# A long convolution on TensorE: unrolled with a hop of 128 tokens, or looped with operands of every third token

## The chip, the cores and the metric

One Trainium2 chip, one program on all 8 of its cores (two dies of four). The metric is the device time of the slowest core in microseconds, as the median of several runs. The cores share no work after the launch: each computes one of four stretches of one of two sequences, from the inputs to its own part of the output.

## What is computed

The reference is a model of two layers on x of shape (2, 2048, 256). In the kernel every core holds 2048 token positions (its stretch ends at the last of them) of 256 channels. The change touches one step of the second layer, a long convolution with an implicit filter (a Hyena-like operator):

```
u = short_conv3(h @ w_in + b_in)          # 3 * 256 channels, split into x0, x1, v
v = v * x1
y[t] = sum_{s=0}^{1023} k[s] * v[t - s]   # per channel, causal, 1024 taps
y = (y + v * filt_bias) * x0
x = x + ga * (y @ w_out + b_out)
k = (sin-network of 3 layers)(positions) * (decay + 0.05)   # 1024 taps, 256 channels
```

Of y only the last 768 positions are needed (`LOC0` = 1280 to `S` = 2048); they draw on v from `WIN0` = 256 on. All of this is in float32.

## The kernel before, in words

The program is a row of stages, each a block in which the five engines run their own instruction streams, ordered by semaphores; a block ends when all engines have reached its end. Layer 0 (attention and a feed-forward part) takes the first 1157 us, the convolution 1157 to 1432 us, the rest (two local attention layers) the time after that. The stages that the change touches are these.

**setup** (L175). Beside other work the filter's taps are made: `taps` (L198) holds them behind `P - 1` zeros. For each half of the channels ScalarE's `lay_out` (L255) copies nine shifted pieces of 159 values into `spread[:, c, :, lag]` (L259), with the lag as the innermost index, and stores that to the DRAM tensor `kpad` (L262). ScalarE waits for both stores at the end of the setup (L278).

**conv_inputs** (L1396). The tokens from 256 on are worked in four tiles of 448. Per tile TensorE projects (L1440), ScalarE brings the sums from PSUM to `U` (L1476), VectorE computes the short convolution and writes the product v backwards in time into `VB` (L1526). Then a "turn" builds windows of v: TensorE transposes two chunks of 128 channels of 128 tokens of `VB` (L1457), two windows a turn, into one of two PSUM banks, and ScalarE copies each window to a column of `R` (L1485), `R[p, channel, j]` being the token that lies p before the newest of window j. There are `NJ` = 56 windows, one every 32 tokens. In the last tile every other turn is copied by VectorE (L1536). The order on TensorE is project(0), project(1), turn(0), project(2), turn(1), project(3), turn(2), turn(3), ScalarE's order is the same. SyncE loads the first four strips (below) meanwhile.

**long_conv** (L1542). For a channel, 32 outputs m (`OW`) times 24 rows i (`NI`) are one product: the stationary operand is 24 columns of `R` (windows), the moving one is a strip of the filter, 32 shifted values for each of 128 partitions, and 9 such products (`LAGS`), each 128 tokens further back, are summed in PSUM. Four channels lie side by side in the four groups of 32 columns of the array (`QUADS`). 256 channels times 9 lags are 2304 matmuls, which appear as 4608 matmul records, since a float32 product is two passes. They are written out one after the other (L1562 to L1570). A strip holds 8 channels: per partition and channel 32 x 9 = 288 neighbouring values of `kpad`, 128 x 8 = 1024 packets of 1152 bytes. There are 32 strips in a ring of four buffers: SyncE loads strip g when TensorE has finished group g - 4 (L1557). A PSUM bank holds 16 sets of 32 columns, that is 8 groups; when it is full ScalarE copies it to SBUF in four pieces and issues four stores to `y_dram` (L1574 to L1584).

**conv_out** (L1590). SyncE loads `y_dram`, then the gate, the projection and the residual follow.

Of the kernel before, what the change touches and what calls it, by code (L numbers as in the profile page):

```python
# [11 lines left out]

# [1 line left out]

# [8 lines left out]
F32 = mybir.dt.float32  # L23
# [8 lines left out]
P = 128  # L32
D = 256
DC = D // P
# [19 lines left out]

FO = 64
UC = 3 * D // P
OW = 32
NI = (S - LOC0) // OW
NJ = (S - WIN0) // OW
TAIL = P - OW  # L60
LAGS = -(-(NT + OW - 1) // P)
JOFF = (LOC0 - WIN0) // OW
GAP = P // OW
QUADS = 4
NX = P + OW - 1
KW = NX * LAGS
NPAD = P * (LAGS - 1) + NX
assert JOFF >= GAP * (LAGS - 1) and NI <= 32 and P - 1 + NT <= NPAD
STRIP = 8
STRIPS = 4  # L70
TWO_PI = 2.0 * np.pi
# [103 lines left out]
def setup(core, H, weights, wm, wm_in):  # L175
# [13 lines left out]
    with ExitStack() as st:  # L189
# [13 lines left out]
        with nc.Block() as block:  # L203
# [41 lines left out]
            @block.scalar  # L245
            def _(act):
                act.dma_start(first[:], io["f_first"]).then_inc(net_in, 16)
                act.wait_ge(c_in, 16)
                nc.scalar.activation(cs[:], cT[:], ACT.Silu).then_inc(c_act, 1)

                def sine(layer):
                    act.wait_ge(arg_s, 6 * (layer + 1))
                    nc.scalar.activation(h[:], arg[:], ACT.Sin).then_inc(sin_s, 1)

                def lay_out(c):  # L255

# [63 lines left out]
            def _(dve):  # L320
# [21 lines left out]
                def decayed(c):  # L342
                    for k in range(2):
                        dve.wait_ge(tap_ps, 2 * c + k + 1)
                        at = slice(P - 1 + k * HT, P - 1 + (k + 1) * HT)
# [1016 lines left out]

def tokens_back(VB, c, tokens):

    return backwards(VB[:, c], S + TAIL - tokens.stop, tokens.stop - tokens.start)


class Strips:
# [3 lines left out]
    def __init__(self, core, st):  # L1372
        self.core = core
        self.n = D // STRIP
        self.buf = [st.enter_context(core.nc.sbuf_tensor(f"strip{k}", [P, STRIP, OW, LAGS], F32)) for k in range(STRIPS)]
# [15 lines left out]
def conv_inputs(core, H, VB, X0, R, W, strips):  # L1391
# [28 lines left out]
    with ExitStack() as st:  # L1420
# [6 lines left out]
        with nc.Block() as block:  # L1427
# [7 lines left out]
            def _(pe):  # L1435
# [57 lines left out]

            @block.vector
            def _(dve):
                nc.vector.memset(VB[:, :, 0:TAIL], 0.0)
# [43 lines left out]
def long_conv(core, R, strips):  # L1540

    nc, PS = core.nc, core.PS
    strip_used, y_ps, y_sb, y_out = (core.sem("lc_" + n) for n in "strip_used y_ps y_sb y_out".split())
    SETS = 512 // OW
    BANKS = D // (QUADS * SETS)
    SPS = STRIP // QUADS
    with ExitStack() as st:
        Y = [st.enter_context(nc.sbuf_tensor(f"lc_Y{k}", [P, SETS, OW], F32)) for k in range(BANKS)]  # L1550
        with nc.Block() as block:

            @block.sync
            def _(sp):
                for g in range(STRIPS, strips.n):
                    sp.wait_ge(strip_used, g - STRIPS + 1)
                    strips.load(sp, g)  # L1557

            @block.tensor
            def _(pe):  # L1560
                for g in range(strips.n):
                    pe.wait_ge(strips.loaded[g % STRIPS], 16 * (g // STRIPS + 1))  # L1562
                    for i in range(SPS):
                        bank, at = divmod(g * SPS + i, SETS)
                        for lag in range(LAGS):
                            j0 = JOFF - GAP * lag
                            for q in range(QUADS):
                                c = i * QUADS + q
                                mm = nc.tensor.matmul(PS[32 * q:32 * q + NI, bank, at * OW:(at + 1) * OW], R[:, g * STRIP + c, j0:j0 + NI],  # L1569
                                                      strips.buf[g % STRIPS][:, c, :, lag], start=(lag == 0), stop=(lag == LAGS - 1))  # L1570
                    mm.then_inc(strip_used, 1)

            @block.scalar
            def _(act):  # L1574
                for bank in range(BANKS):
                    act.wait_ge(strip_used, (bank + 1) * SETS // SPS)
                    for q in range(QUADS):
                        at = slice(32 * q, 32 * q + NI)
                        op = nc.scalar.copy(Y[bank][at].rearrange("m s n -> m (s n)"), PS[at, bank])
                    op.then_inc(y_sb, 1)  # L1580
                    act.wait_ge(y_sb, bank + 1)
                    dst = core.y_dram.rearrange("(s q) (m n) -> q m s n", q=QUADS, n=OW)
                    for q in range(QUADS):
                        act.dma_start(dst[q, :, bank * SETS:(bank + 1) * SETS], Y[bank][32 * q:32 * q + NI]).then_inc(y_out, 16)  # L1584
                act.wait_ge(y_out, 16 * QUADS * BANKS)


def conv_out(core, VB, X0):
# [678 lines left out]
def program(nc, io):  # L2267
    with ExitStack() as stack:
# [25 lines left out]
                ffn0(core, H, W)  # L2294
        with nc.cleanup_on_exit():
            with ExitStack() as st:
                VB = st.enter_context(nc.sbuf_tensor("VB", [P, DC, TAIL + S - WIN0], F32))
# [53 lines left out]
def stretch_constants(k):  # L2351

    end = ENDS[k]
    pad = np.arange(S) < S - end
    window = WIN0 + OW * np.arange(NJ)[None] + P - 1 - np.arange(P)[:, None]
# [96 lines left out]
```

## Time and profile before

| what | us |
|---|---|
| median of 3 runs | 1850.96 |
| the runs | 1841.41, 1850.96, 1857.05 |
| the profiled execution: span of its slowest core (core 1) | 1848.6 |
| the spans of its eight cores | 1828.4 to 1848.6 |
| TensorE busy with matmuls in the span | 1524.4 (82%) |
| VectorE, ScalarE busy | 937.9 (51%), 641.6 (35%) |
| conv_inputs, from its first instruction to its last | 1175 to 1239 |
| long_conv, first to last matmul | 1239.1 to 1407.5 |

The page gives the span, from the first instruction of the program to the last, and no time around it. PE is TensorE's matmuls, PEld its weight loads, DVE VectorE, ACT ScalarE, POOL GpSimd, SP SyncE; a q behind an engine is its sequencer or the DMAs that it issues. A line of the timeline has the start and the length of a run of like instructions, how many there are, and the idle time before them with what ended it; "issue" means that nothing the profile shows was waited for. The granted clock is the share of 2.4 GHz that TensorE had.

### The profile page before, as it was taken

The page shows a single profiled execution, that of the slowest core. Times are in us where ns is not written, and L with a number is a line of the kernel's source. Part 1 is how long each engine was busy: PE and PEld are TensorE (multiplying, and loading weights), DVE is VectorE, ACT ScalarE, POOL GpSimd, SP SyncE. Part 2 cuts the span into 40 slices and gives each one's busy share as a digit, 9 for nine tenths or more (in the row PEclk, how much of TensorE's full clock was granted, in tenths as well). Part 3 has the DMA queues.
Part 4 walks back from the last instruction along what each step waited for, and adds up shares of the span by engine and source line. Part 5 has one row for each costly group of instructions (what it writes and reads, how often), then busy time and mean ns, then how long its engine had stood idle before and what let it go on. Part 6 is the DMA issues. An engine that isn't in the chain of part 4 may idle for free. (4 is left out here: it accounts for less than half of the span.)

```text
span 1848.6 us, 30004 instructions; the slowest of 8 cores (1828.4 to 1848.6 us)
## 1 busy us (share of the span) xinstructions
PE 1524.4 (82%) x12544; PEld 976.7 (53%) x12544; DVE 937.9 (51%) x1802; ACT 641.6 (35%) x1099; POOL 39.7 (2%) x118
## 2 busy tenths in 40 slices
PE   6743999999999777999989999874443689878996
PEld 2611333333332335899978999443442345475556
DVE  5643888888881038643386432760001354355536
ACT  3610656566568422111111110450001345334433
POOL 0200000000000000000000000000000000000000
PEclk9865999999999878999999999986677798789979
DMA  5231001101000021211112110407772200110001
GB/s 166 99 112 61 20 25 39 32 30 37 25 7 7 27 82 46 69 57 46 40 49 70 48 57 12 121 22 224 230 233 59 91 1 1 36 62 1 1 1 59
DMA packets 78527, 111.13 MB, mean 60 GB/s; under 512 B 15420, under 2 KB 64924, under 8 KB 78135
## 3 DMA queue, kind: packets, MB, share of 16 engines
q1 hardware_dynamic: 71762, 106.95, 18.8%
q10 hardware_dynamic: 6630, 2.27, 0.5%
q8 instruction: 99, 1.62, 0.4%
q14 instruction: 36, 0.29, 0.1%
HBM read 97.73 MB, written 11.15 MB: 59 GB/s over the span
## 5 line engine op out<-in xcount | busy, mean ns | idle before, releaser
L921 DVE TENSOR_REDUCE a0s_mx<-PS 128x1 f32<-128x512 f32 (+2 forms) x608 | 342.2, 618 | 93.4 <-PE PS L969 88.3
L944 ACT ACTIVATE a0s_PT<-PS 128x1024 f32<-128x1024 f32 (+7 forms) x384 | 277.6, 761 | 225.6 <-PE PS L986 179.6
L969 PE MATMUL PS<-a0s_KS,a0s_QS 97*128 97x512 bf16 (+2 forms) x608 | 200.6, 373 | 0.6 <-DVE a0s_mx L921 0.4
L986 PE MATMUL PS<-a0s_QS,a0s_KS 100*128 100x512 bf16 (+3 forms) x640 | 172.2, 345 | 29.6 <-DMA a0s_QS<-a0s_mrow 27.9
L1002 PE MATMUL PS<-a0s_PT,a0s_VU 128*17 128x384 f32 (+3 forms) x1856 | 183.2, 416 | 0.0
L1243 PE MATMUL PS<-f_B,f_w_hi 128*128 128x448 f32 x384 | 142.8, 372 | 21.2 <-DVE f_B L501 14.1
L1569 PE MATMUL PS<-strip,R 128*24 128x32 f32 x4608 | 77.5, 241 | 91.9 <-issue 90.9
L1244 PE MATMUL PS<-f_B,f_w_hi 128*128 128x448 f32 x384 | 141.6, 369 | 0.0
L1245 PE MATMUL PS<-f_B,f_w_lo 128*128 128x448 f32 x384 | 141.5, 369 | 0.0
L1284 ACT ACTIVATE f_tmp<-PS,f_sh 128x448 f32<-128x448 f32 x64 | 40.7, 636 | 276.1 <-PE PS L1245 276.1
L1569 PEld LDWEIGHTS PS<-strip,R 128*24 128x24 f32 x4608 | 72.5, 130 | 97.1 <-issue 97.1
L1244 PE MATMUL PS<-f_A,f_w_hi 128*128 128x448 f32 x320 | 117.3, 367 | 0.0
L1243 PE MATMUL PS<-f_A,f_w_hi 128*128 128x448 f32 x320 | 117.3, 367 | 0.0
L1245 PE MATMUL PS<-f_A,f_w_lo 128*128 128x448 f32 x320 | 117.3, 367 | 0.0
L969 PEld LDWEIGHTS PS<-a0s_KS,a0s_QS 97*128 97x128 bf16 x608 | 56.3, 99 | 98.0 <-DVE a0s_mx L921 57.6
L986 PEld LDWEIGHTS PS<-a0s_QS,a0s_KS 100*128 100x128 bf16 x640 | 54.3, 98 | 72.8 <-DMA a0s_QS<-a0s_mrow 28.5
L1615 DVE TENSOR_TENSOR co_gbo<-mod,co_bo 128x2 f32<-128x2 f32 x1 | 0.2, 161 | 179.4 <-DMA co_fb<-in_h_fb 179.4
L1243 PEld LDWEIGHTS PS<-f_B,f_w_hi 128*128 128x128 f32 x384 | 72.7, 189 | 33.1 <-issue 24.4
L1245 PEld LDWEIGHTS PS<-f_B,f_w_lo 128*128 128x128 f32 x384 | 72.7, 189 | 6.5
L1244 PEld LDWEIGHTS PS<-f_B,f_w_hi 128*128 128x128 f32 x384 | 72.7, 189 | 6.4
L1911 ACT ACTIVATE a_P<-PS,a_nb,a_rq 128x256 f32<-128x256 f32 (+1 forms) x80 | 43.6, 549 | 92.0 <-DVE a_nb L1983 92.0
L968 PE MATMUL PS<-mask,lower 128*128 128x128 bf16 x224 | 51.5, 230 | 26.6 <-DMA a0s_QS<-stack_rows 26.4
(255 smaller groups left out, 2323.9 us busy)
## 6 DMA issues: line engine op xcount, KB each, us to landing
strip<-kpad SPq DMA_DIRECT2D x32, 1152.0 KB, 7.1
f_raw<-in_h SPq DMA_DIRECT2D x32, 512.0 KB, 3.4
qk_parts<-a0p_parts SPq DMA_DIRECT2D x24, 256.0 KB, 2.9
f_raw<-in_w SPq DMA_DIRECT2D x16, 256.0 KB, 2.6
a0s_QS<-qk_parts SPq DMA_DIRECT2D x16, 192.0 KB
a0s_KS<-qk_parts SPq DMA_DIRECT2D x16, 192.0 KB
a_wqkv<-in_wqkv SPq DMA_DIRECT2D x2, 1536.0 KB, 10.7
f_w<-in_l_w SPq DMA_DIRECT2D x2, 1364.0 KB
```

The lines of the kernel that those rows point to most:

```text
L921: nc.vector.tensor_reduce(mx[h % 2][:, q, j:j + 1], ps[:, 0:w], AX_X, ALU.max).then_inc(p1_read, 1)
L944: nc.scalar.activation(PT[kt % NPT][:, 1024 * g + lo:1024 * (g + 1)], src[:, lo:1024], ACT.Exp).then_inc(exp_done, 1)
L968: nc.tensor.matmul(ps[:, w - P:w], core.lower[:], core.mask[:, ABOVE], start=True, stop=True)
L969: nc.tensor.matmul(ps[:, 0:w], qs[0:STK, q * P:(q + 1) * P], ks[0:STK, j * T0:j * T0 + w], start=not diag, stop=True, skip_group_check=dia ...
L986: mm = nc.tensor.matmul(ps[:, lo - qc * T0:T0], KS[h % RING][:, kt * P:(kt + 1) * P], QS[h % RING][:, lo:(qc + 1) * T0], start=not diag, s ...
L1002: mm = nc.tensor.matmul(PS[32 * g:32 * g + HD0 + 1, OB, i0 * P:T0], VU[h % RING][:, kt], probs[:, g, i0:], start=(kt == 0), stop=(kt >= ends),
L1243: nc.tensor.matmul(out, w_hi, x_hi[:, k, cols(t)], start=(k == 0), stop=False)
L1244: nc.tensor.matmul(out, w_hi, x_lo[:, k, cols(t)], start=False, stop=False)
L1245: mm = nc.tensor.matmul(out, w_lo, x_hi[:, k, cols(t)], start=False, stop=(k == n_k - 1))
L1284: nc.scalar.activation(tmp[p % TMP][:], PS[:, DENSE_BANK + i % 4, 0:T], ACT.Gelu, scale=sh[:, c.o:c.o + 1]).then_inc(gelu_s, 1)
L1569: mm = nc.tensor.matmul(PS[32 * q:32 * q + NI, bank, at * OW:(at + 1) * OW], R[:, g * STRIP + c, j0:j0 + NI], strips.buf[g % STRIPS][:, c, ...
L1911: op = nc.scalar.activation(Pb[s % 4][:, j, ks], scores(s, ks)[:, j], ACT.Exp, bias=heads(nb, att, s)[:, j:j + 1], scale=heads(rq, att, s) ...
```

## The change

The windows of v now hold every third token (`STRIDE` = 3), so one product spans 384 tokens and three such spans (`LAGS` = 3) cover the filter. The three residues r are three operands: each takes the strip shifted by r. An output row is 64 wide (`OW`), there are 12 rows, and 3 x 3 = 9 products a channel, as before nine. A strip has 66 x 3 = 198 values a partition and channel. There are 72 windows: `newest(j)` names the newest token of each, and the turns of a tile are sorted by it. The spreading of the taps has 3 pieces of 447 values.

TensorE's part is a loop of eight passes over four groups. Since its instructions then name fixed addresses, VectorE copies the eight channels of `R` that a group needs into a ring `Rs` of four; group g writes PSUM bank g % 4; and each group waits for three semaphores (staged, freed, loaded) and clears them. ScalarE empties a bank after every group (four copies of 12 x 128), frees it, and stores after every eighth group.

```diff
-OW = 32
+OW = 64
+STRIDE = 3
+SPAN = STRIDE * P
+LAGS = -(-(NT + OW - 1) // SPAN)
 NI = (S - LOC0) // OW
-NJ = (S - WIN0) // OW
-TAIL = P - OW
-LAGS = -(-(NT + OW - 1) // P)
-JOFF = (LOC0 - WIN0) // OW
-GAP = P // OW
+GAP = SPAN // OW
+NHOP = NI + GAP * (LAGS - 1)
+NJ = STRIDE * NHOP
+OLDEST = S - NI * OW + OW - SPAN * LAGS
-NX = P + OW - 1
+MOVES = OW + STRIDE - 1
+NX = STRIDE * (P - 1) + MOVES
+FRONT = OW - 1
+def newest(j):
+    r, hop = divmod(j, NHOP)
+    return LOC0 + OW * (hop - GAP * (LAGS - 1)) + OW - 1 - r
...
                     for lag in range(LAGS):
-                        op = nc.scalar.copy(spread[:, c, :, lag], taps[:, c, lag * P:lag * P + NX])
+                        op = nc.scalar.copy(spread[:, c, :, lag], taps[:, c, lag * SPAN:lag * SPAN + NX])
...
-        src = bass.AP(self.core.kpad.tensor, g * STRIP * KW, [[LAGS, P], [KW, STRIP], [1, OW * LAGS]])
+        src = bass.AP(self.core.kpad.tensor, g * STRIP * KW, [[STRIDE * LAGS, P], [KW, STRIP], [1, MOVES * LAGS]])
...
-        first = 0 if u == 0 else (u * T - P) // OW + 1
-        last = NJ - 1 if u == WINDOW.n - 1 else ((u + 1) * T - P) // OW
-        turns += [(u, range(j, min(j + 2, last + 1))) for j in range(first, last + 1, 2)]
+        ready = [j for j in range(NJ) if newest(j) < WINDOW.at(u).stop and (u == 0 or newest(j) >= WINDOW.at(u).start)]
+        ready.sort(key=newest)
+        turns += [(u, ready[n:n + 2]) for n in range(0, len(ready), 2)]
...
-                            newest = S + TAIL - (WIN0 + OW * j + P)
+                            first = S - 1 - newest(j)
                             for c in range(DC):
                                 mm = nc.tensor.transpose(PS[:, 6 + n % 2, i * D + c * P:i * D + (c + 1) * P],
-                                                         VB[:, c, newest:newest + P], core.ident[:])
+                                                         VB[:, c, first:first + SPAN - STRIDE + 1:STRIDE], core.ident[:])
...
+            @block.vector
+            def _(dve):
+                for g in range(strips.n):
+                    wait(dve, group_done, g - STRIPS + 1)
+                    nc.vector.tensor_copy(Rs[g % STRIPS][:], R[:, g * STRIP:(g + 1) * STRIP]).then_inc(staged[g % STRIPS], 1)
...
-                for g in range(strips.n):
-                    pe.wait_ge(strips.loaded[g % STRIPS], 16 * (g // STRIPS + 1))
-                    for i in range(SPS):
-                        bank, at = divmod(g * SPS + i, SETS)
-                        for lag in range(LAGS):
-                            j0 = JOFF - GAP * lag
...
+                with pe.Fori(0, strips.n // STRIPS):
+                    for b in range(STRIPS):
+                        pe.wait_ge(staged[b], 1)
+                        pe.sem_clear(staged[b])
+                        pe.wait_ge(freed[b], 1)
+                        pe.sem_clear(freed[b])
+                        pe.wait_ge(strips.loaded[b], 16)
+                        pe.sem_clear(strips.loaded[b])
+                        for i in range(SPS):
+                            for lag, r in itertools.product(range(LAGS), range(STRIDE)):
+                                j0 = r * NHOP + GAP * (LAGS - 1 - lag)
+                                for q in range(QUADS):
+                                    c = i * QUADS + q
+                                    mm = nc.tensor.matmul(PS[32 * q:32 * q + NI, b, i * OW:(i + 1) * OW],
+                                                          Rs[b][:, c, j0:j0 + NI],
+                                                          strips.buf[b][:, c, r:r + OW, lag], start=(lag == 0 and r == 0),
+                                                          stop=(lag == LAGS - 1 and r == STRIDE - 1))
+                        mm.then_inc(group_done, 1)
...
+                for g in range(strips.n):
+                    act.wait_ge(group_done, g + 1)
                     for q in range(QUADS):
+                        rows = slice(32 * q, 32 * q + NI)
+                        op = nc.scalar.copy(Y[rows, g * SPS:(g + 1) * SPS], PS[rows, g % STRIPS, 0:SPS * OW].rearrange("p (s n) -> p s n", n=OW))
+                        if q == QUADS - 1 and g + STRIPS < strips.n:
+                            op.then_inc(freed[g % STRIPS], 1)
+                    if (g + 1) % PER_PART == 0:
+                        part, slots = g // PER_PART, slice((g + 1 - PER_PART) * SPS, (g + 1) * SPS)
+                        act.drain().then_inc(y_sb, 1)
+                        act.wait_ge(y_sb, part + 1)
+                        for q in range(QUADS):
+                            act.dma_start(dst[q, :, slots], Y[32 * q:32 * q + NI, slots]).then_inc(y_out, 16)
```

## Rows read from the trace of the kernel before

**Rows 1.** The page: granted clock and traffic in 40 slices of 46 us.
```profile
PEclk9865999999999878999999999986677798789979
DMA  5231001101000021211112110407772200110001
GB/s 166 99 112 61 20 25 39 32 30 37 25 7 7 27 82 46 69 57 46 40 49 70 48 57 12 121 22 224 230 233 59 91 1 1 36 62 1 1 1 59
```
**Rows 2.** Groups by cost, 1239 to 1414 us: busy, mean ns | idle before, releasers.
```profile
L1569 PE MATMUL PS<-strip,R 128*24 128x32 f32 x4608 | 77.5, 241 | 91.9 <-issue 90.9 <-PEq L1427 1.1
L1579 ACT COPY lc_Y<-PS 24x512 f32<-24x512 f32 x16 | 9.2, 577 | 161.9 <-PE PS L1569 161.7
```
**Rows 3.** Timeline of TensorE in the long convolution: start, us, what.
```profile
1239.10 3.56 PE L1569 MATMUL PS<-strip,R 128*24 128x32 f32 x218 [1.07 <-PEq L1427]
1243.56 2.14 PE L1569 MATMUL PS<-strip,R 128*24 128x32 f32 x128 [0.90 <-issue]
1250.58 2.17 PE L1569 MATMUL PS<-strip,R 128*24 128x32 f32 x128 [4.88 <-issue]
1256.50 2.15 PE L1569 MATMUL PS<-strip,R 128*24 128x32 f32 x128 [3.75 <-issue]
...
1402.97 2.15 PE L1569 MATMUL PS<-strip,R 128*24 128x32 f32 x128 [1.84 <-issue]
1406.71 0.79 PE L1569 MATMUL PS<-strip,R 128*24 128x32 f32 x38 [1.59 <-issue]
```
**Rows 4.** Windows over three bursts: PE and PEld busy, granted clock, DMA share, GB/s.
```profile
1250.58:1252.75 2.17, 2.17 (x128) 2.04 (x128) 0.50 0.83 296
1271.28:1273.42 2.14, 2.14 (x128) 2.00 (x128) 0.81 0.25 64
1402.97:1405.12 2.15, 2.15 (x128) 2.00 (x128) 1.00 0.04 8
```
**Rows 5.** Windows in conv_inputs, line 1440 (448 columns) alone, same columns.
```profile
1175.30:1181.10 5.80, 5.80 (x8) 2.75 (x9) 0.50 0.75 198
1185.30:1191.20 5.90, 5.90 (x16) 2.82 (x16) 1.00 0.95 269
```
**Rows 6.** DMA view of 1239 to 1408 us: queues, then the strips' issues.
```profile
q1 hardware_dynamic: 29120, 33.03, 64.3%
q10 hardware_dynamic: 4752, 0.59, 2.3%
q8 instruction: 35, 0.57, 1.6%
strip<-kpad SPq DMA_DIRECT2D x28, 1152.0 KB, 7.0
```
**Rows 7.** Window over the first four strip loads: PE, PEld, DVE, ACT, POOL, clock, DMA.
```profile
1176.20:1195.80 19.60, 17.24 (x52) 8.74 (x50) 14.51 (x30) 8.76 (x16) 0.00 (x0) 0.87 0.86 241
```
**Rows 8.** Timeline of ScalarE in conv_inputs: the windows of R.
```profile
1192.01 5.67 ACT L1485 ACTIVATE R<-PS,ci_valid 128x256 f32<-128x256 f32 x11
...
1206.31 7.16 ACT L1485 ACTIVATE R<-PS,ci_valid 128x256 f32<-128x256 f32 x14
...
1232.13 1.23 ACT L1485 ACTIVATE R<-PS,ci_valid 128x256 f32<-128x256 f32 x2 [0.84 <-PE PS L1457]
1234.20 1.23 ACT L1485 ACTIVATE R<-PS,ci_valid 128x256 f32<-128x256 f32 x2 [0.84 <-PE PS L1457]
```
**Rows 9.** Timeline of VectorE at the end of conv_inputs.
```profile
1227.56 0.51 DVE L1517 TENSOR_SCALAR ci_C<-ci_U,ci_fw,ci_fb 128x448 f32<-128x448 f32 x1
...
1237.17 1.18 DVE L1536 TENSOR_SCALAR R<-PS,ci_valid 128x256 f32<-128x256 f32 x2 [0.84 <-PE PS L1457]
```
**Rows 10.** Timeline of ScalarE in the setup.
```profile
46.84 2.75 ACT L259 COPY ft_spread<-ft_taps 128x159 f32<-128x159 f32 x9
```
**Rows 11.** Timeline of ScalarE at the end of the long convolution.
```profile
1407.55 2.34 ACT L1579 COPY lc_Y<-PS 24x512 f32<-24x512 f32 x4 [38.47 <-PE PS L1569]
1409.92 1.94 ACTq L1584 DMA_DIRECT2D y_dram<-lc_Y  x4
```

More of the change, by code:

```diff
@@ L15 @@
+import itertools
 from contextlib import ExitStack
@@ L56 @@
 UC = 3 * D // P
-OW = 32
+OW = 64
+STRIDE = 3
+SPAN = STRIDE * P
+LAGS = -(-(NT + OW - 1) // SPAN)
 NI = (S - LOC0) // OW
-NJ = (S - WIN0) // OW
-TAIL = P - OW
-LAGS = -(-(NT + OW - 1) // P)
-JOFF = (LOC0 - WIN0) // OW
-GAP = P // OW
+GAP = SPAN // OW
+NHOP = NI + GAP * (LAGS - 1)
+NJ = STRIDE * NHOP
+OLDEST = S - NI * OW + OW - SPAN * LAGS
 QUADS = 4
-NX = P + OW - 1
+MOVES = OW + STRIDE - 1
+NX = STRIDE * (P - 1) + MOVES
 KW = NX * LAGS
-NPAD = P * (LAGS - 1) + NX
-assert JOFF >= GAP * (LAGS - 1) and NI <= 32 and P - 1 + NT <= NPAD
+FRONT = OW - 1
+NPAD = SPAN * (LAGS - 1) + NX
+assert SPAN % OW == 0 and NI <= 32 and FRONT + NT <= NPAD and OLDEST <= WIN0
+def newest(j):
+    r, hop = divmod(j, NHOP)
+    return LOC0 + OW * (hop - GAP * (LAGS - 1)) + OW - 1 - r
 STRIP = 8
@@ L344, in decayed @@
                         dve.wait_ge(tap_ps, 2 * c + k + 1)
-                        at = slice(P - 1 + k * HT, P - 1 + (k + 1) * HT)
+                        at = slice(FRONT + k * HT, FRONT + (k + 1) * HT)
                         nc.vector.tensor_tensor(taps[:, c, at], PS[:, TAPS + k, 0:HT], decay[:, c, k * HT:(k + 1) * HT],
@@ L1363, in tokens_back @@
 def tokens_back(VB, c, tokens):
-    return backwards(VB[:, c], S + TAIL - tokens.stop, tokens.stop - tokens.start)
+    return backwards(VB[:, c], S - tokens.stop, tokens.stop - tokens.start)
 class Strips:
@@ L1374, in __init__ @@
         self.n = D // STRIP
-        self.buf = [st.enter_context(core.nc.sbuf_tensor(f"strip{k}", [P, STRIP, OW, LAGS], F32)) for k in range(STRIPS)]
+        self.buf = [st.enter_context(core.nc.sbuf_tensor(f"strip{k}", [P, STRIP, MOVES, LAGS], F32)) for k in range(STRIPS)]
         self.loaded = [core.sem(f"strip_in{k}") for k in range(STRIPS)]
     def load(self, sp, g):
-        src = bass.AP(self.core.kpad.tensor, g * STRIP * KW, [[LAGS, P], [KW, STRIP], [1, OW * LAGS]])
+        src = bass.AP(self.core.kpad.tensor, g * STRIP * KW, [[STRIDE * LAGS, P], [KW, STRIP], [1, MOVES * LAGS]])
         sp.dma_start(self.buf[g % STRIPS][:].rearrange("p c n l -> p c (n l)"), src).then_inc(self.loaded[g % STRIPS], 16)
@@ L1495, in _ @@
             def _(dve):
-                nc.vector.memset(VB[:, :, 0:TAIL], 0.0)
+                nc.vector.memset(VB[:, :, S - WIN0:], 0.0)
                 for b in range(2):
@@ L1544, in long_conv @@
     nc, PS = core.nc, core.PS
-    strip_used, y_ps, y_sb, y_out = (core.sem("lc_" + n) for n in "strip_used y_ps y_sb y_out".split())
-    SETS = 512 // OW
-    BANKS = D // (QUADS * SETS)
+    group_done, y_sb, y_out = (core.sem("lc_" + n) for n in "group_done y_sb y_out".split())
+    staged = [core.sem(f"lc_staged{k}") for k in range(STRIPS)]
+    freed = [core.sem(f"lc_freed{k}") for k in range(STRIPS)]
     SPS = STRIP // QUADS
+    SLOTS = D // QUADS
+    PARTS = 4
+    PER_PART = strips.n // PARTS
     with ExitStack() as st:
-        Y = [st.enter_context(nc.sbuf_tensor(f"lc_Y{k}", [P, SETS, OW], F32)) for k in range(BANKS)]
+        Rs = [st.enter_context(nc.sbuf_tensor(f"lc_R{k}", [P, STRIP, NJ], F32)) for k in range(STRIPS)]
+        Y = st.enter_context(nc.sbuf_tensor("lc_Y", [P, SLOTS, OW], F32))
         with nc.Block() as block:
@@ L1555, in _ @@
                 for g in range(STRIPS, strips.n):
-                    sp.wait_ge(strip_used, g - STRIPS + 1)
+                    sp.wait_ge(group_done, g - STRIPS + 1)
                     strips.load(sp, g)
+            @block.vector
[3 more added lines that the diff above has]
+                    nc.vector.tensor_copy(Rs[g % STRIPS][:], R[:, g * STRIP:(g + 1) * STRIP]).then_inc(staged[g % STRIPS], 1)
             @block.tensor
@@ L1560, in _ @@
             def _(pe):
-                for g in range(strips.n):
-                    pe.wait_ge(strips.loaded[g % STRIPS], 16 * (g // STRIPS + 1))
-                    for i in range(SPS):
-                        bank, at = divmod(g * SPS + i, SETS)
-                        for lag in range(LAGS):
-                            j0 = JOFF - GAP * lag
[L1567 to L1571, printed above, removed]
+                with pe.Fori(0, strips.n // STRIPS):
[16 more added lines that the diff above has]
+                        mm.then_inc(group_done, 1)
@@ L1573, in _ @@
             @block.scalar
             def _(act):
-                for bank in range(BANKS):
-                    act.wait_ge(strip_used, (bank + 1) * SETS // SPS)
-                    for q in range(QUADS):
[L1578 to L1584, printed above, removed]
@@ L1585, in _ @@
-                act.wait_ge(y_out, 16 * QUADS * BANKS)
+                for b in range(STRIPS):
+                    act.sem_inc(freed[b], 1)
+                dst = core.y_dram.rearrange("(s q) (m n) -> q m s n", q=QUADS, n=OW)
+                for g in range(strips.n):
+                    act.wait_ge(group_done, g + 1)
+                    for q in range(QUADS):
+                        rows = slice(32 * q, 32 * q + NI)
[8 more added lines that the diff above has]
+                            act.dma_start(dst[q, :, slots], Y[32 * q:32 * q + NI, slots]).then_inc(y_out, 16)
@@ L1588, in conv_out @@
+                act.wait_ge(y_out, 16 * QUADS * PARTS)
 def conv_out(core, VB, X0):
@@ L2296, in program @@
             with ExitStack() as st:
-                VB = st.enter_context(nc.sbuf_tensor("VB", [P, DC, TAIL + S - WIN0], F32))
+                VB = st.enter_context(nc.sbuf_tensor("VB", [P, DC, S - OLDEST], F32))
                 X0 = st.enter_context(nc.sbuf_tensor("X0", [P, DC, S - KEEP0], F32))
@@ L2354, in stretch_constants @@
     pad = np.arange(S) < S - end
-    window = WIN0 + OW * np.arange(NJ)[None] + P - 1 - np.arange(P)[:, None]
+    window = np.array([newest(j) for j in range(NJ)])[None] - STRIDE * np.arange(P)[:, None]
     return {"pad_keys": np.where(pad, np.float32(-BIG), np.float32(0))[None],
```

## The prediction

> **What bounds the kernel now.** I read the page's slices first. Three slices, some 1250 to 1390 us, stand out by 224 to 233 GB/s where most others move under 70, and there the TensorE clock falls to 0.6 and 0.7 [rows 1]. The groups by cost say what it is: the 4608 matmul records of the long convolution (2304 matmuls, two passes each in fp32) are busy for 77.5 us and idle for 91.9 us, of which 90.9 are "issue": no semaphore ended the wait [rows 2]. ScalarE's evictions waited for it, so this stage, 1239.1 to 1407.5 us, stands whole on the path: 168.4 us of 1848.6.
>
> The timeline of TensorE shows the shape of those 90.9 us: after a first burst of 218 records every burst has 128 matmul records (with their weight loads 256 instructions), 2.15 us long, and then a gap. From 1243.56 to 1402.97 us there are 33 such periods, 4.83 us each [rows 3]. The queue views give the reason: 35 packets of code, 0.57 MB, fell into the stage, 16 KB each, one per 256 instructions [rows 6]. So TensorE waits for its own code, one block of 256 instructions at a time. Before any strip is under way, a block took 3.05 us (128 records before the first burst's end, 1240.51, to 1243.56), against 4.83 with the strips moving: the fetch suffers from the strip loads.
>
> What bounds it next are these loads. The first four run alone: 4.72 MB in the 19.6 us of [rows 7], 4.9 us a load; at that rate 28 loads take 137 of the 168 us. TensorE's own work is third: 16.8 ns a record, the same at a granted clock of 0.50, 0.81 and 1.00 [rows 4], so it is the issue, not the array, that sets it.
>
> **The change, part by part.**
>
> *Fewer bytes per strip.* Still 1024 packets a load, of 198 instead of 288 values (792 instead of 1152 bytes). In the stage a 1152-byte packet took 0.643 x 16 x 169 us / 29120 = 59.7 ns, and a 128-byte one 0.023 x 16 x 169 / 4752 = 13.1 ns [rows 6]. A straight line gives 43.3 ns for 792 bytes, a factor of 0.725, so 3.55 us a load. Ends: by bytes alone 3.4 us, by packets alone 4.9. I take 3.55, since two sizes of this very stage fix the line.
>
> *Wider outputs, fewer rows.* Records stay 4608, with 64 moving columns instead of 32 and 12 stationary ones instead of 24. A 448-column record took 0.73 us at clock 0.50 and 0.37 at 1.00 [rows 5], so 64 columns take 53 ns at full and 105 at half clock. At half clock 32 columns already need 52 ns, yet records come every 16.8 [rows 4]: the four column groups run beside each other. Hence 64 columns cost 16.8 ns a record (issue) at full clock and 105/4 = 26 ns at half; 144 records a group of eight channels: 2.42 to 3.8 us. I take 2.42 to 3.5, under or level with the load.
>
> *The loop.* The body holds four groups: 576 matmul records, as many weight loads and some 25 waits and clears, 1180 instructions or 4.6 blocks, run eight times. No row here shows TensorE taking a branch. Two ends: code that stays costs nothing after the first pass; code that is fetched anew costs each pass the blocks it touches (5.6 on average, for it need not begin on one), each 3.05 to 4.83 us, and 2.15 us at the jump, where no burst covers the fetch. I take the first end: [rows 3] show the fetcher one block ahead, but nothing that throws an executed block out, and this loop goes back over five. The first pass pays as now: records 1 to 576 ended about 19.1 us after the first (1256.50 + 1.7).
>
> The Trainium skill (Runtime: NRT & Kernel Launch, section Instruction fetch mechanics) speaks against this: a taken branch to code outside a window of two blocks forces a fetch. By that rule the loop gains nothing. The same section gives TensorE 2048 instructions of memory, which would hold this body; the trace agrees with its refills of 256 instructions, and no run here shows the jump.
>
> *The stage in sum.* First pass 19.1 us. Its last group frees the buffer for load 7, while loads 4 to 6 have landed. Then 25 loads in a row, 25 x 3.55 = 88.8; 2.1 us from issue to the first packet and to landing (7.0 in the median [rows 6] less 4.9); the last group 2.4. Together 112.4 against 168.4: -56.0.
>
> *Staging, clears and rings.* VectorE copies 576 values a group. The nearest row, 448 values, took 0.51 us [rows 9], so 0.65; VectorE is idle in this stage, and only the first copy is on the path: +0.8 with its hop. ScalarE now evicts four times 128 columns a group. By 512 columns in 0.585 us [rows 11] and 159 in 0.305 [rows 10] 128 take 0.28: 1.1 us a group, and four PSUM banks stand between it and TensorE. After every eighth group it drains and issues four stores (1.94 us [rows 11]); that hides behind the banks, and would cost 3 x 3 us if they were full. SyncE waits for the end of a group as now; behind it in its queue are only later loads. At the end one bank's eviction shrinks from 2.34 to 1.1 us: -1.2.
>
> *More windows in the inputs' stage.* 72 windows instead of 56, by tile 9, 21, 21, 21 against 11, 14, 14, 17. ScalarE writes each into R in 0.51 us (7.16 us for 14), and TensorE waits for it [rows 8]; the next tile's projections stand behind these transposes on TensorE. So -2, +7 and +7 windows, 0.51 us each: +6.1. In the last tile ScalarE and VectorE take turns of two windows, two every 2.07 us [rows 8, 9]; 11 turns instead of 9: +2.1. Sum +8.2. Below: VectorE's own chain covers part, +4. Above: transposes that read every third token might load more slowly (no row), +14.
>
> *The filter's layout at the start.* Two times nine copies of 159 values in 2.75 us [rows 10] become two times three of 447, 0.53 us each by the line above: 1.6 us. Both halves lie ahead of the store that ends the setup: -2.3.
>
> Sum: -56.0 + 0.8 - 1.2 + 8.2 - 2.3 = -50.5. From the profiled span of 1848.6 that is 1798.1; the median of the runs lies 2.4 above that span, so **1800.5 us**.
>
> **The rivals.**
>
> *The code does not stay.* Each pass fetches 5.6 blocks and misses at the jump. Strips are lighter, so a block takes between 3.05 and 4.83; at 4.3: 8 x (5.6 x 4.3 + 2.15) = 210 us, +41.5 on the stage, +5.5 for the other terms: **1898 us**, slower. At 3.05 it would be 154 us and 1842. It is slower from a block time of 3.25 us on. For it: nothing ever comes from more than one block ahead in [rows 3]. Against it: no row shows an executed block thrown out, and the body fills no more than five. This is where the rule of the Trainium skill named above leads too.
>
> *The loads cost by the packet.* 1024 packets stay 1024; at 4.9 us a load the stage is 19.1 + 122.5 + 2.1 + 2.4 = 146.1: -22.3, +5.5: **1834 us**. For it: loads alone reached only 0.86 of the engines' time [rows 7]. Against it: 13.1 against 59.7 ns a packet [rows 6].
>
> *TensorE at half clock.* Wider records at clock 0.5 take 3.8 us a group: 19.1 + 28 x 3.8 = 125.5, -43 + 5.5: **1813 us**. For it: now about half of the stage is granted 0.5. Against it: those grants came with bursts of 2.15 us and longer gaps, and the gaps shrink. It lies inside the forecast's own range.
>
> *The change doesn't do what it says:* TensorE loops, but waits per group for VectorE or ScalarE. Their work, 0.65 and 1.1 us a group, is too short for that; I leave it 0.02, near 1830.
>
> **How the numbers follow.** Forecast with its half-clock variant 0.63, 1780 to 1825: its lower end has loads at 3.2 us (25 x 0.35 = 9 less), +4 in the inputs' stage, and all engines at ease, its upper end the half clock and +14. Loads by the packet 0.13, half of it on either side of 1832. Code not kept 0.22, from 1842 to 1920. A measurement of this kernel tells about 1% (18.5 us) from no change. Faster by over 1% (below 1832): 0.63 + 0.06 + 0.01 = 0.70. Within 1%: 0.07 of the packets' case and 0.04 of the code's, with 0.01 of the last: 0.12. Slower by over 1% (above 1869): 0.18. The range that holds 8 in 10 runs from 1780 to 1850: it takes in the forecast, the packets' case and the lightest fetch; beyond it lie most of the code's case and little below.
>
> **What would show it.** Right: within the stage, no gaps on TensorE put down to issue after the first 20 us; few packets of code in the loop; bursts of 144 records, each ended by a wait for a strip; loads back to back at 3.4 to 3.8 us; the stage near 112 us; the inputs' stage 8 us longer. Wrong: gaps every 128 records all through the stage (the code does not stay), some 45 code packets in it; loads still 4.9 us; TensorE's bursts longer than 2.4 us a group; or a first pass far from 19 us. If the stage shrinks as said and the total does not, the inputs' stage took more than I give it.

## The result

| | before | after |
|---|---|---|
| median of 4 runs each, us | 1854.01 | 1799.91 |
| the profiled execution's own time | | 1798.39 |
| its slowest core | 1848.6 (core 1) | 1796.6 (core 3) |
| spans of the eight cores | 1828.4 to 1848.6 | 1778.9 to 1796.6 |
| mean of the eight spans | 1836.3 | 1788.0 |
| long convolution, first to last matmul start, mean of the cores | 167.8 | 115.4 |
| first projection of conv_inputs to that first matmul, mean | 62.9 | 73.1 |
| code packets within the long convolution | 35 | 5 |

The ratio of the times is 0.9736 [0.9705, 0.9767]; 1800.5 was predicted. In one run of each kernel (1918.65 and 1850.41 us) the cores of one die ran longer at a lower granted clock: such runs are left out of the ratios and of all that follows, and the other three have medians of 1850.96 and 1799.50 us.

The page of the changed kernel, the same slices as [rows 1]:

```profile
PEclk9855999999999958999999999999998898989879
DMA  5231001010100031211112111020794200200001
GB/s 176 95 114 65 19 25 39 25 40 24 41 6 7 7 96 30 73 51 59 48 29 65 59 59 48 19 73 5 197 232 115 94 1 1 83 17 1 1 6 56
```

Three slices above 220 GB/s have become 197, 232 and 115, and the clock in them is 0.9, 0.9 and 0.8 where it fell to 0.6 and 0.7. The groups by cost, 1251 to 1371 us, show what fills the stage now (against [rows 2]):

```profile
L1598 PE MATMUL PS<-strip,lc_R 128*12 128x64 f32 x4608 | 106.5, 263 | 13.8 <-DMA strip<-kpad 7.3 <-issue 6.2
L1613 ACT COPY lc_Y<-PS 12x128 f32<-12x128 f32 x128 | 32.8, 256 | 88.4 <-PE PS L1598 87.3
L1580 DVE COPY lc_R<-R 128x576 f32<-128x576 f32 x31 | 14.1, 460 | 92.3 <-PE PS L1598 92.3
```

"Issue" was 90.9 us and is 6.2. In its place TensorE is busy 106.5 us where it was busy 77.5: the second number is the one to remember. The timeline of TensorE says where the 6.2 us lie (against [rows 3]):

```profile
1248.96 0.50 PE L1470 MATMUL PS<-ident,VB 128*128 128x128 f32 x2 [0.61 <-DVE R L1549]
1251.35 4.81 PE L1598 MATMUL PS<-strip,lc_R 128*12 128x64 f32 x183 [1.89 <-DMA strip<-kpad]
1256.43 3.00 PE L1598 MATMUL PS<-strip,lc_R 128*12 128x64 f32 x126 [0.27 <-issue]
1261.73 3.54 PE L1598 MATMUL PS<-strip,lc_R 128*12 128x64 f32 x127 [2.30 <-issue]
1265.95 2.99 PE L1598 MATMUL PS<-strip,lc_R 128*12 128x64 f32 x128 [0.68 <-issue]
1271.88 0.53 PE L1598 MATMUL PS<-strip,lc_R 128*12 128x64 f32 x12 [2.94 <-issue]
1272.69 13.41 PE L1598 MATMUL PS<-strip,lc_R 128*12 128x64 f32 x576 [0.28 <-DMA strip<-kpad]
1286.33 25.82 PE L1598 MATMUL PS<-strip,lc_R 128*12 128x64 f32 x1152 [0.23 <-DMA strip<-kpad]
1315.57 36.27 PE L1598 MATMUL PS<-strip,lc_R 128*12 128x64 f32 x1584 [3.42 <-DMA strip<-kpad]
1353.37 16.31 PE L1598 MATMUL PS<-strip,lc_R 128*12 128x64 f32 x720 [1.53 <-DMA strip<-kpad]
```

All waits for issue stand in the first 576 records, the first pass, with bursts of 126 to 128 records as before. After it there is none: 4032 records with three idle times inside them, each ended by a strip. A pass without such a wait takes 13.0 us. The idle time ahead of 1251.35 is put down to a strip that had landed long before; it is the staging copy.

The queues of the stage, and its strips (against [rows 6]):

```profile
q1 hardware_dynamic: 29120, 22.71, 70.8%
q8 instruction: 5, 0.08, 0.3%
strip<-kpad SPq DMA_DIRECT2D x28, 792.0 KB, 7.5
```

Five packets of code for a body of 4.6 blocks: it was fetched once. In the first pass the loads wait for TensorE's groups. From the fourth one of the stage on they run back to back: on this core 25 loads took 88.9 us from their first packet to their last, 3.55 each (3.47 to 3.64 on the eight cores).

The inputs' stage and the end, on ScalarE (against [rows 8, 11]), and the hop on VectorE (against [rows 9]):

```profile
1208.47 10.75 ACT L1498 ACTIVATE R<-PS,ci_valid 128x256 f32<-128x256 f32 x21
...
1242.30 1.22 ACT L1498 ACTIVATE R<-PS,ci_valid 128x256 f32<-128x256 f32 x2 [0.82 <-PE PS L1470]
1244.33 1.21 ACT L1498 ACTIVATE R<-PS,ci_valid 128x256 f32<-128x256 f32 x2 [0.81 <-PE PS L1470]
...
1369.76 1.06 ACT L1613 COPY lc_Y<-PS 12x128 f32<-12x128 f32 x4 [2.13 <-PE PS L1598]
1370.92 2.03 ACTq L1621 DMA_DIRECT2D y_dram<-lc_Y  x4
```
```profile
1249.50 0.68 DVE L1549 TENSOR_SCALAR R<-PS,ci_valid 128x256 f32<-128x256 f32 x1 [0.60 <-PE PS L1470]
1250.49 1.57 DVE L1580 COPY lc_R<-R 128x576 f32<-128x576 f32 x4 [0.32 <-PEq L1440]
```

A tile has 21 windows at 0.51 us where it had 14, and two turns of the last tile, one by ScalarE and one by VectorE, take 2.03 us. From the last window in `R`, 1250.18, to the first matmul of the long convolution, 1251.35, are 1.2 us. Before it was 0.3 us, for the last window there ended at 1238.79 and the first matmul started at 1239.10:

```profile
1238.06 0.73 ACT L1485 ACTIVATE R<-PS,ci_valid 128x256 f32<-128x256 f32 x1 [0.58 <-PE PS L1457]
```

### The profile page after: what moved, and what is told of

Its sections match the earlier page's. It is cut to its first block and busy times, and to the rows that moved or that the text cites. A ratio compares the mean times of both kernels' runs of the same rounds, so it can differ in the third digit from the quotient of the medians.

```text
span 1796.6 us, 30337 instructions; the slowest of 8 cores (1778.9 to 1796.6 us)
## 1 busy us (share of the span) xinstructions
PE 1551.7 (86%) x12576; PEld 1008.6 (56%) x12576; DVE 954.2 (53%) x1837; ACT 670.3 (37%) x1212; POOL 39.7 (2%) x118
## 5 line engine op out<-in xcount | busy, mean ns | idle before, releaser
L1598 PE MATMUL PS<-strip,lc_R 128*12 128x64 f32 x4608 | 106.5, 263 | 13.8 <-DMA strip<-kpad 7.3
L1598 PEld LDWEIGHTS PS<-strip,lc_R 128*12 128x12 f32 x4608 | 103.3, 104 | 16.8 <-issue 16.8
L512 DVE CAST f_A<-f_tmp 128x448 fp32r<-128x448 f32 x64 | 25.2, 393 | 96.3 <-ACT f_tmp L1297 95.2
```

Source lines behind the costliest of these rows:

```text
L1598: mm = nc.tensor.matmul(PS[32 * q:32 * q + NI, b, i * OW:(i + 1) * OW], Rs[b][:, c, j0:j0 + NI], strips.buf[b][:, c, r:r + OW, lag], start ...
```

## The experiments

Stage lengths below are means over the eight cores of one profiled execution, from the start of the first long-convolution matmul to that of the last. For the changed kernel there are two such executions, 115.4 and 113.7 us, so differences under 2 us say nothing. The kernels of light loads, of six and of seven products compute something else than the reference; each of their stages rests on a single execution.

**The change part by part.** The loop alone undone:

```diff
-with pe.Fori(0, strips.n // STRIPS):
+for p in range(strips.n // STRIPS):
-        pe.wait_ge(staged[b], 1)
-        pe.sem_clear(staged[b])
+        pe.wait_ge(staged[b], p + 1)
```

(so too for `freed` and `loaded`).

> The changed kernel with TensorE's part written out again (2304 matmuls in a row, semaphores counted up, not cleared); operands, strips, staging and banks as in the changed kernel. Theory (TensorE stood still for its code, and the loop ended that): the code packets return to some 99 in the whole program, gaps come back every 128 records, a block takes between 3.05 and 4.83 us, near 4.0 with the lighter strips; the stage is some 36 x 4.0 = 145 us against 118, the total near 1828. Rival (the strips' loads were the bound, and their fewer bytes brought the gain): the stage stays at 115 to 120 us and the total at 1800, whatever the code does.

The stage took 158.1 us; runs of 1836.02 and 1846.47. Timeline of TensorE, then the queue of code:

```profile
1261.68 2.98 PE L1595 MATMUL PS<-strip,lc_R 128*12 128x64 f32 x128 [1.32 <-issue]
1266.51 3.03 PE L1595 MATMUL PS<-strip,lc_R 128*12 128x64 f32 x128 [1.84 <-issue]
1270.08 3.01 PE L1595 MATMUL PS<-strip,lc_R 128*12 128x64 f32 x127 [0.53 <-issue]
```
```profile
q8 instruction: 36, 0.59, 1.3%
```

The gap every 128 records is back, all through the stage (32 to 35 waits for issue on each core). So the loop is worth 158.1 - 115.4 = 42.7 us, and the lighter strips with the wider outputs, without it, 167.8 - 158.1 = 9.7 us. Then the other half alone, the loop with the strips and windows of before:

```diff
-OW = 64
-STRIDE = 3
+OW = 32
+STRIDE = 1
```

> The changed kernel with 32 outputs, a stride of 1 and nine lags of 128 (56 windows, strips of 288 values), so the loop, the staging and the banks of four groups without the new operands. Theory (with the code out of the way the strips' loads bound the stage, at 4.75 us each): 21 + 2 + 25 x 4.75 + 2.4 = 144 us of stage, the inputs' stage 9 us shorter than in the changed kernel: near 1818. Rival (the loop alone brings the gain, loads are hidden): the stage is at or under 118 us and the total 1790 or less. In the records' spacing: 16.8 ns at 32 columns, if the width made it 21.7.

136.7 us, and a ratio of 0.9831 [0.9763, 0.9899]. What TensorE's idle time before these matmuls ended on (us, times), and the code:

```profile
  DMA strip<-kpad: 56.1, 27
  issue: 7.0, 3
```
```profile
q8 instruction: 5, 0.08, 0.2%
```

The code stays and TensorE waits for 27 strips in place of it. The two halves need each other: the loop takes away the code's wait, and what is then late are the strips. Alone they are worth 31.1 and 9.7 us of the stage, together 52.4. The operands have a price ahead of the stage, though: with the old ones the inputs' stage and the hop behind it take 62.7 us as a mean, with the new ones 73.1. So of the 21.3 us of stage that the operands add to the loop about half is paid back; the mean spans are 1801.3 and 1788.0 us.

**How much code stays.** A body of eight groups, 9.2 blocks, four passes:

```diff
-with pe.Fori(0, strips.n // STRIPS):
-    for b in range(STRIPS):
+with pe.Fori(0, strips.n // (2 * STRIPS)):
+    for b in 2 * list(range(STRIPS)):
```

> The changed kernel with a loop body of eight groups (two rounds of the ring of four), run four times: some 2360 instructions or 9.2 blocks of 256. Theory (TensorE keeps code that has run, up to a capacity between 5 and 9 blocks): the body does not stay, code packets near those of the written-out kernel (about 95), gaps in every pass, the total near the written-out kernel's 1828, or over it by the jumps. Rival (what has run stays, also nine blocks): code is fetched in the first pass alone, some 10 packets in the stage, which costs one pass of four groups more at the pace of the first, +8 us: near 1808.

```profile
  issue: 45.8, 31
  DMA strip<-kpad: 14.6, 4
```
```profile
q8 instruction: 42, 0.69, 1.6%
```

174.3 us, longer than the code written out (158.1), and a ratio of 1.0042 [1.0009, 1.0075]: the loop's whole gain is gone. 42 packets are 4 x 10.5 blocks, and they are spread over the whole stage, so each pass fetched all of its code anew. The same body with only the first six, or seven, of a channel's nine products (the others are left out of the sum), 1586 and 1842 instructions:

```diff
-for lag, r in itertools.product(range(LAGS), range(STRIDE)):
+for lag, r in list(itertools.product(range(LAGS), range(STRIDE)))[:KEPT]:
```

> The loop body of eight groups, run four times, with six of the nine products a channel (three are left out, so the convolution lacks them): 8 x 192 + 50 = 1586 instructions or 6.2 blocks. Theory (what has run stays as long as the body keeps under some eight blocks, 2048 instructions): code packets only in the first pass, 7 or 8 in the stage, no gaps put down to issue after it. Rival (the limit lies at five blocks or so): about 4 x 7 packets and gaps in every pass.

> The same with seven of the nine products (two are left out): 8 x 224 + 50 = 1842 instructions or 7.2 blocks, of which it touches eight or nine. Theory (eight blocks are kept): 8 or 9 packets in the stage if the block fetched ahead at the end throws nothing out, else a few more a pass, up to 4 x 9. Rival (the limit lies at six or seven blocks): 4 x 8 to 4 x 9 packets and gaps in every pass.

Idle time of TensorE and code with six, then with seven:

```profile
  DMA strip<-kpad: 23.2, 19
  issue: 7.6, 3
```
```profile
q8 instruction: 7, 0.11, 0.2%
```
```profile
  issue: 36.3, 25
  DMA strip<-kpad: 17.3, 4
```
```profile
q8 instruction: 34, 0.56, 1.3%
```

The stage took 104.6 us with six and 145.2 us with seven, for a sixth more work. 6.2 blocks stay, 7.2 are fetched every pass; the limit lies between 1586 and 1842 instructions, and the change's body of 1180 clears it. In packets it lies between 7 and 8.5 a pass (34 in four passes), for a body need not begin on a block, and so touches more blocks than its length fills.

**What bounds the stage now.** Loads from the fifth strip on carry 32 of the 198 values of each row (the rest of the products is of older values):

```diff
+LIGHT = 32
...
+n = MOVES * LAGS if g < STRIPS else LIGHT
-src = bass.AP(self.core.kpad.tensor, g * STRIP * KW, [[STRIDE * LAGS, P], [KW, STRIP], [1, MOVES * LAGS]])
+src = bass.AP(self.core.kpad.tensor, g * STRIP * KW, [[STRIDE * LAGS, P], [KW, STRIP], [1, n]])
```

> The changed kernel with the loads of strips 4 to 31 cut to 32 values a packet (128 bytes, 0.9 us of engines' time a load): the filter values behind them are those of the first four strips, so the convolution of channels 32 to 255 is not the reference's. Theory (loads at 3.5 us bound the stage, TensorE's own 3.13 us a group stands close behind): the waits for strips after the first pass vanish, 21 + 28 x 3.15 = 109 us, about 1791. Rival (the strips' traffic itself slows TensorE's records): spacing falls from 21.7 ns toward 16.8, 21 + 28 x 2.42 = 89 us, about 1771. Second rival (the load is not a bound at all): no change, 118 us.

106.8 us: the strips cost the stage 8.6 (6.9 against the repeat of the changed kernel below). Some 3.4 of them lie in the first pass, which took 16.4 us and not 19.8: its waits for code were 1.4 to 2.5 us on the eight cores, against 3.6 to 6.7 in both executions of the changed kernel, so traffic of strips makes the code come later. What is left is nearly all TensorE's own work. Two windows within the stage, this line alone (busy of PE and PEld, granted clock, DMA share, GB/s), then two of the changed kernel, the second at the start of the stage on core 0:

```profile
1280.00:1300.00 20.00, 19.86 (x890) 19.38 (x885) 0.81 0.34 51
1320.00:1340.00 20.00, 19.86 (x894) 19.40 (x886) 0.81 0.32 50
```
```profile
1290.00:1311.00 21.00, 20.93 (x954) 20.69 (x945) 1.00 1.00 226
...
1246.50:1251.50 5.00, 4.96 (x188) 4.96 (x192) 0.50 0.02 5
```

A record takes 20 us / 892 = 22 ns at clock 0.81 and 21 / 954 = 22 at 1.00: neither the strips nor, between these two, the clock set it. At 0.50 (1.2 GHz) it is 4.96 us / 188 = 26.4 ns, also with next to no traffic: there the clock does. Its moving operand has a value every 12 bytes, for `lag` is innermost. With the same light loads and the values of a product next to each other (the products then take filter values in another order):

```diff
-self.buf = [st.enter_context(core.nc.sbuf_tensor(f"strip{k}", [P, STRIP, MOVES, LAGS], F32)) for k in range(STRIPS)]
+self.buf = [st.enter_context(core.nc.sbuf_tensor(f"strip{k}", [P, STRIP, LAGS, MOVES], F32)) for k in range(STRIPS)]
...
-strips.buf[b][:, c, r:r + OW, lag]
+strips.buf[b][:, c, lag, r:r + OW]
```

> The kernel of light loads (strips 4 to 31 carry 32 values a packet, so most of the convolution is not the reference's) with the strip read lag by lag as if the 66 values of a lag stood side by side: the moving operand of a matmul is 64 neighbouring values, not every third; the values are therefore in another order, also for the first four strips. Theory (the distance of 12 bytes between moving values slows the records to 21.9 ns): spacing falls to 15 to 17 ns, 2.4 us a group, a pass near 9.7 us, the stage near 86 us. Rival (64 columns cost 21.9 ns however they lie): passes stay at 13.0 us, the stage at 107.

82.4 us. The same view on two of its cores, 1 and 2, and at the start of the stage on core 6:

```profile
1270.00:1290.00 20.00, 19.54 (x1163) 18.80 (x1155) 0.81 0.40 62
...
1270.00:1290.00 20.00, 19.39 (x1304) 18.36 (x1296) 1.00 0.48 71
...
1249.55:1254.85 5.30, 5.24 (x200) 5.25 (x204) 0.50 0.03 6
```

Within a group the median spacing, from start to start, is 16.2 ns at 0.81 and 14.0 at 1.00, where the old layout has 21.9 at both: now the clock shows, and the distance of the moving values cost 21.9 - 14.0 = 7.9 ns a record at full clock. At 0.50 it is 5.24 us / 200 = 26.2 ns, as with the old layout: there the distance costs nothing. With light loads, the old layout and products of 32 columns in place of 64 (half of each output row is left out):

```diff
+COLS = 32
...
-PS[32 * q:32 * q + NI, b, i * OW:(i + 1) * OW]
+PS[32 * q:32 * q + NI, b, i * OW:i * OW + COLS]
-strips.buf[b][:, c, r:r + OW, lag]
+strips.buf[b][:, c, r:r + COLS, lag]
```

> The kernel of light loads with 32 of the 64 moving columns in every matmul: half of the outputs of a row are left out (what PSUM held is stored in their place), the strip's distance of 12 bytes, the 12 stationary columns, the loop and the loads as there. Theory (the width sets 21.9 ns): spacing 15 to 17 ns, a pass near 9 us, the stage near 80 us. Rival (the distance between moving values, or what a matmul costs to issue in this loop): a pass stays near 13.0 us.

```profile
1262.00:1282.00 20.00, 19.00 (x1482) 17.55 (x1475) 0.76 0.51 76
```

70.2 us and 11.4 ns within a group at 0.81 and at 1.00 (13.2 at 0.50), under the 15 to 17 expected: half the columns, about half the spacing, so at 12 bytes a moving column costs some 0.35 ns at these two clocks.

**Versions that might be faster.** Every second strip loaded by ScalarE:

```diff
-for g in range(STRIPS, strips.n):
+for g in range(STRIPS, strips.n, 2):
...
 act.wait_ge(group_done, g + 1)
+if g % 2 and g + STRIPS < strips.n:
+    strips.load(act, g + STRIPS)
```

> The changed kernel with the loads of odd strips issued by ScalarE, of even ones by SyncE. In the changed kernel a load's first packet moves when the one before is at its last, and the kernel of light loads was 8.6 us shorter in this stage. Theory (loads one behind the other leave the engines idle at each seam, which costs most of these 8.6 us): the waits for strips after the first pass shrink, the stage is 108 to 111 us against 115.4, the total 4 to 7 us under the changed kernel's. Rival (the packets' own time is the limit, 64 x 49 ns an engine and load = 3.15 us, with contention on top): no difference beyond 2 us.

Beside it, on the same chip, the changed kernel once more:

> The changed kernel as it is, for the comparison with the two queues on the same chip: near 1800, the stage 115 us as a mean over the cores.

113.7 us in both; ratios 0.9762 [0.973, 0.9794] and 0.9744 [0.9707, 0.9781]. A second queue buys nothing. Last, the real loads, and VectorE lays each strip out with its values side by side in a second ring before TensorE reads it; a strip's buffer is free for the next load once it is copied:

```diff
-sp.wait_ge(group_done, g - STRIPS + 1)
+sp.wait_ge(copied, g - STRIPS + 1)
...
+dve.wait_ge(strips.loaded[g % STRIPS], 16 * (g // STRIPS + 1))
+nc.vector.tensor_copy(Ss[g % STRIPS][:].rearrange("p c l n -> p c n l"), strips.buf[g % STRIPS][:]).then_inc(copied, 1)
...
-strips.buf[b][:, c, r:r + OW, lag]
+Ss[b][:, c, lag, r:r + OW]
```

> The changed kernel with one step more: VectorE copies each loaded strip into a second ring in which the 64 values of a matmul stand side by side, and a strip's buffer is free for the next load as soon as it is copied. Theory (TensorE's 21.9 ns come from the distance of 12 bytes, and loads 4 to 7 wait for groups held up by the code of the first pass): spacing 14 to 16 ns, loads back to back from the start, 1.7 + 28 x 3.45 + 5 = 103 us of stage against 115; the total 8 to 12 us under the changed kernel's, a ratio to the kernel before of 0.967 to 0.970. Rival (VectorE's copy of 1584 values and the staging need over 3.2 us a group): the stage stays at 110 to 120 us, ratio 0.972 to 0.978.

107.1 us, ratio 0.977 [0.9726, 0.9814]: the stage is 8.3 us shorter (6.6 against the repeat), between the theory's 103 us and the rival's 110, and the time is not measurably shorter. Its groups by cost, then the timeline of TensorE:

```profile
L1601 PE MATMUL PS<-lc_S,lc_R 128*12 128x64 f32 x4608 | 87.7, 252 | 26.4 <-remote 15.7 <-issue 10.2
L1583 DVE COPY lc_S<-strip 128x1584 f32<-128x1584 f32 x32 | 51.1, 1595 | 42.6 <-DMA strip<-kpad 26.5 <-PE PS L1601 15.8 <-PEq L1440 0.3
```
```profile
1262.75 3.18 PE L1601 MATMUL PS<-lc_S,lc_R 128*12 128x64 f32 x127 [3.21 <-issue]
1269.29 3.61 PE L1601 MATMUL PS<-lc_S,lc_R 128*12 128x64 f32 x128 [3.36 <-issue]
```

Records start every 14.0 ns at 1.00 and 16.2 at 0.81, as with the light loads. On the two slowest cores TensorE is 18.8 us less busy and waits 12.6 us more: for the copies behind the strips ("remote", the view's word where it finds no instruction that ended the wait), and in the first pass, 23 to 26 us where it was 18.6 to 22.2, for code. Copies here let loads start earlier, beside the code's fetch. That this is why the code comes later agrees with the light loads, where less traffic made the waits shorter; no experiment here separates it.

**Why a shorter stage can leave the time alone.** With light loads the stage was 8.6 us shorter, the mean span 5.9, but the slowest core stood at 1796.7 as before. Its span and that of core 4, then the stretch behind conv_out, which no kernel here changes, on the same two cores (PE, PEld, DVE, ACT and POOL busy, clock, DMA share, GB/s):

```profile
core 0: 1796.7 us, clock 0.897
...
core 4: 1770.0 us, clock 0.913
```
```profile
1404.60:1796.70 392.10, 336.35 (x1580) 220.15 (x1580) 190.74 (x491) 161.59 (x395) 0.00 (x0) 0.86 0.06 19
...
1399.50:1770.00 370.50, 316.62 (x1580) 209.61 (x1580) 190.68 (x491) 161.19 (x395) 0.00 (x0) 0.92 0.06 20
```

The same 1580 matmuls took 392.1 us at a granted clock of 0.86 and 370.5 at 0.92. A core's share of this is not the change's and picks the slowest core, which was core 3, 7 and 5 in the three runs of the changed kernel; gains under some 10 us are read from the mean of the cores.

## Why the prediction was right

**The code.** The forecast stood on code that stays once executed, and it did: 5 packets, waits for issue in the first pass alone, and 42.7 us back when the loop is written out. What the rival of 1898 us supposed, code fetched anew in each pass, came true in the body of eight groups, so it was a matter of size; its price did not, for that stage took 174.3 us where the rival had 210. The rule of the Trainium skill (Runtime: NRT & Kernel Launch, section Instruction fetch mechanics), that a taken branch out of a window of two blocks forces a fetch, does not hold here: 4.6 and 6.2 blocks stayed. The 2048 instructions that the same section gives TensorE are eight blocks, and the runs agree with that: seven packets for a body stayed, and 8.5 a pass, for a body of 1842 instructions, did not.

**The stage.** Predicted -56.0, measured -52.4 in the mean. The first pass was put at 19.1 us and took 19.8 (18.6 to 22.2). The 25 loads behind it were put at 3.55 us each and took 3.55, so the rival of 1834 us, loads by the packet, was wrong. That the figure fits so well is in part luck: with the old strips in the same loop a load of 1152 bytes a packet took 4.5 us (25 loads in 110.8 to 114.8 us), not 4.9, and from there to 3.55 is a factor of 0.79, not 0.725. The term that failed is "64 columns cost 16.8 ns a record (issue)": it was 21.9, so a group took 3.2 us, inside the 2.42 to 3.5 taken but by another mechanism. The reasoning that four column groups share the array gave 105 / 4 = 26 ns at half clock, and there it is borne out in either layout (26.4 and 26.2). At full clock it gives 53 / 4 = 13.3 ns, which is borne out only with values side by side (14.0): with a value every 12 bytes the distance sets 21.9, a limit that the prediction did not have. Nor were the 16.8 ns a spacing: a burst of [rows 4] less its last record, (2.15 - 0.24) / 127, is 15.0, as in the loop with the old strips. The error was small in the sum because the loads, 3.5 us a group, stood just above: predicted as the bound with TensorE beneath, they turned out 8.6 us on top of TensorE's 106.8. It shows at the end of the stage: the last matmul starts 5.5 us behind the last strip's last packet as a mean, where a landing and a group of 2.4 us had been said.

**The clock.** The rival at half clock, 1813 us, had its price right, 26 ns a record, and its condition wrong: 0.50 was granted for 13.6 of the 118.1 us on the shown core, 1.00 for the rest, so that the stage ran at 0.94 to 0.98. In the repeat it ran at 0.77 to 0.80, mostly at a granted 0.81, where a record still takes 21.9 ns, and was no longer for it.

**The price.** The inputs' stage with the staging hop was put at 8.2 + 0.8 and took 10.2 more: the hop grew by 0.9 (0.3 to 1.2 us), windows cost 0.51 us as said, but the last two tiles with their eleven more windows grew from 16.0 to 22.9 us, 6.9 where 5.7 were said. What took the other 1.2 us isn't shown. The staging copy took 0.46 us (0.65 predicted), an eviction 0.256 (0.28), the last bank 1.06 us instead of 2.34 (-1.2 was the term). The filter's layout copies went from 2.75 to 2.05 us a half, where 1.6 was expected, a gain of 1.4 and not of 2.3. That the setup still ended 2.9 us sooner as a mean came from the store behind them, which landed 3.8 us after the last copy and not 5.2: a term that the prediction did not have. Up to the first projection 2.4 us of it are left, which is within the spread of the cores (1166.9 to 1179.6 us). Behind the first group no wait of TensorE ended on VectorE or ScalarE, as the rival that the change doesn't do what it says would have had it.

**The sum.** -50.5 was predicted. The mean of the cores moved by -2.4 (ahead of conv_inputs), +10.2, -52.4 and -3.8 (behind the stage, where -1.2 was expected): -48.3 with rounding. Of the -3.8 only 0.8 lie ahead of conv_out's first matmul, where the smaller last bank works; 2.7 lie behind conv_out, in a stretch that the change does not touch. The slowest cores differ by 52.0, the medians of three runs by 51.5. So the mechanism was right and the time came within a microsecond by luck: the stage fell 3.6 us short and the inputs' stage cost 1.2 more than said, and the untouched stretch and the choice of the slowest core made up for that.

## What to carry to other kernels

Where the timeline shows equal bursts of 128 matmul records with gaps put down to "issue", and the code queue one packet a burst, the engine waits for its code: a loop whose body stays removes it, but price first what is late next, for here the loop with the old strips gave 31 of the 52 us. Count the body's instructions: 1586 stayed, 1842 did not, and the body of eight groups, too long to stay, made the stage longer than no loop (174.3 against 158.1 us). And look at the distance of a moving operand's values before taking a spacing from other matmuls: at full clock 64 columns took 21.9 ns with values every 12 bytes and 14.0 side by side, and at half clock 26 either way.

## What the runs showed of the hardware

- Executed code stays available on TensorE for a loop of 6.2 blocks and not for one of 7.2. The step is sharp: 7 packets against 34, that is 8.5 a pass.
- Strip traffic delays the fetch of code: the first pass waited 1.4 to 2.5 us for it with light loads, 3.6 to 6.7 with the real ones.
- The distance of the moving values can set the spacing of float32 matmuls in four column groups: 64 columns at 12 bytes took 21.9 ns at a granted 0.81 and 1.00 alike, side by side 16.2 ns at 0.81 and 14.0 at 1.00. At 0.50 both took 26. 32 columns took 11.4 ns at 12 bytes (13.2 at 0.50) and 15.0 at 36 bytes. The 36-byte value came with 24 stationary columns, so it isn't a clean comparison.
- Loads from one queue ran back to back at 226 GB/s with 792-byte packets, the engines' share at 1.00, and a second queue added nothing.
- The untouched last 380 us of the program differed by 21.6 us between cores of one run, along with the granted clock of 0.86 and 0.92.
